# Row table of the attention layer stored tile by tile on two queues, one extra gather ahead of it, scores repeated from three bf16 parts

### What is the reference?

```python
N, E, C = 625, 10000, 256            # nodes, edges (sorted by dst), channels
def _L1_gnn_ref(x, edge_index, edge_attr, Wn, bn, We, be, attn):
    h = x @ Wn.T + bn
    e = edge_attr @ We.T + be
    a = leaky_relu(sum((h[src] + e) * attn, axis=-1), 0.01)   # one score per edge
    m = segment_max(a, dst)
    a = exp(a - m[dst])
    a = a / (segment_sum(a, dst)[dst] + 1e-16)
    return relu(segment_sum(h[src] * a[..., None], dst))
# called as: x = x + _L1_gnn_ref(_layernorm(x), edge_index, edge_attr_128, ...)
```

### What was edited?

Lines of the diff for the table, the extra gather and the constants:

```diff
+            for t in range(0, NT, 2):                       # SyncE
+                sp.wait_ge(s("xn_done"), t + 1)
+                sp.dma_start(table[t * TP:(t + 1) * TP, :], nodes[:, t, :]).then_inc(s("table"), 16)
             sp.dma_start(wnT[:, :, :], A["wnT"]...).then_inc(s("w"), 16)
...
             norm_pool(nc, m, pool, st, steps)               # GpSimd
-            pool.wait_ge(s("table"), 32)
+            pool.indirect_dma_start(
+                out=G[:, 0, :], out_offset=None, in_=A["x"],
+                in_offset=bass.IndirectOffsetOnAxis(ap=m.srci[:, 0:1], axis=0),
+            ).then_inc(s("early_rows"), 16)
+            pool.wait_ge(s("early_rows"), 16)
+            pool.wait_ge(s("table"), 16 * NT)
...
-            act.wait_ge(s("xn_done"), NT)                   # ScalarE's queue
-            start_bands(act, table.rearrange("(t p) c -> p t c", p=TP), nodes[:, :, :], s("table"))
+            for t in range(1, NT, 2):
+                act.wait_ge(s("xn_done"), t + 1)
+                act.dma_start(table[t * TP:(t + 1) * TP, :], nodes[:, t, :]).then_inc(s("table"), 16)
...
-            steps.settle()                                  # VectorE, before the node scores
+            steps(nc.vector.tensor_copy(unit[:, :], m.ident[0:TP, 0:TP]))
+            steps(nc.vector.tensor_scalar(seat[:, 0:1], m.pcol[0:3 * HE, :], float(HE), float(-HE), ALU.is_ge, ALU.mult))
+            steps.do(nc.vector.tensor_scalar(seat[:, 1:2], m.pcol[0:3 * HE, :], float(2 * HE), float(-HE), ALU.is_ge, ALU.mult))
+            steps.do(nc.vector.tensor_tensor(seat[:, 0:1], seat[:, 0:1], seat[:, 1:2], ALU.add))
+            steps.do(nc.vector.tensor_tensor(seat[:, 0:1], seat[:, 0:1], m.pcol[0:3 * HE, :], ALU.add))
+            steps.do(nc.vector.tensor_scalar(pick3[:, :], m.iota[0:3 * HE, 0:HE], seat[:, 0:1], None, ALU.is_equal), s("consts"))
```

Lines for the scores (HE is 40; `thirds`, `at`, `pick3` and `unit` are bf16):

```diff
+            words = [word_of(dve, m.words2, c) for c in range(E // CH)]
             picked("src", 0, 1)
...
-            steps.do(nc.vector.scalar_tensor_tensor(a[:, :], got[:, :], 0.01, got[:, :], ALU.mult, ALU.max), s("a"))
-            dve.wait_ge(s("a_turned"), 1)
-            steps(nc.vector.tensor_copy(at[:, :], m.ps[0:ET, 2, 0:TP]), s("at"))
+            steps.do(nc.vector.scalar_tensor_tensor(a[:, :], got[:, :], 0.01, got[:, :], ALU.mult, ALU.max))
+            halves, left = a[:, :].rearrange("p (h e) -> p h e", h=2), got[:, :].rearrange("p (h e) -> p h e", h=2)
+            steps.do(nc.vector.tensor_copy(thirds[:, :, 0, :], halves))
+            steps.do(nc.vector.tensor_tensor(left, halves, thirds[:, :, 0, :], ALU.subtract))
+            steps.do(nc.vector.tensor_copy(thirds[:, :, 1, :], left))
+            steps.do(nc.vector.tensor_tensor(thirds[:, :, 2, :], left, thirds[:, :, 1, :], ALU.subtract), s("a"))
+            dve.wait_ge(s("a_turned"), 2)
+            steps(nc.vector.tensor_copy(at[:, :, :], m.ps[0:3 * HE, 2, 0:2 * TP].rearrange("p (h n) -> p h n", h=2)), s("at"))
...
-                word = word_of(dve, m.words2, c)
+                word = words[c]
...
-            nc.tensor.transpose(m.ps[0:ET, 2, 0:TP], a[:, :], m.ident[0:TP, 0:TP]).then_inc(s("a_turned"), 1)
+            pe.wait_ge(s("consts"), 1)
+            for v in range(2):
+                nc.tensor.matmul(m.ps[0:3 * HE, 2, v * TP:(v + 1) * TP], thirds[:, v, :, :].rearrange("p j e -> p (j e)"),
+                                 unit[:, :], start=True, stop=True).then_inc(s("a_turned"), 1)
...
                     ins = nc.tensor.matmul(arow[c % 3][:, u // 4, u % 4 * TP:(u % 4 + 1) * TP],
-                                           m.ident[0:ET, e:e + 1].to_broadcast([ET, TP]), at[:, :], start=True, stop=True)
+                                           pick3[:, e % HE:e % HE + 1].to_broadcast([3 * HE, TP]), at[:, e // HE, :],
+                                           start=True, stop=True)
```

More of the change, by code:

```diff
@@ L1023, in l1_gnn @@
         w = sb("w", [TP, ET])
-        at = sb("at", [ET, TP])
+        HE = ET // 2
+        thirds = sb("thirds", [TP, 2, 3, HE], BF16)
+        at = sb("at", [3 * HE, 2, TP], BF16)
+        pick3 = sb("pick3", [3 * HE, HE], BF16)
+        seat = sb("seat", [3 * HE, 2])
+        unit = sb("unit", [TP, TP], BF16)
         dcol = sb("dcol", [TP, 8])
```

### Where does the old version spend its time?

How to read it: one execution, slowest core, us unless ns; L and a number is a source line. 1 busy time by engine, 2 the same in 40 slices (tenths; PEclk the granted TensorE clock), 3 DMA queues, 4 the chain that set the end, 5 groups by cost and what they waited for, 6 DMA issues and landing times. The chain is left out here.

```text
span 915.7 us, 11725 instructions
## 1 busy us (share of the span) xinstructions
PE 725.0 (79%) x3152; PEld 499.2 (55%) x3153; DVE 427.5 (47%) x1192; ACT 197.4 (22%) x426; POOL 275.6 (30%) x247
## 2 busy tenths in 40 slices
PE   4889989898269377579869999785448997678977
PEld 2554434376248277557647777553347775443354
DVE  6867957562587745343332111614521115645410
ACT  4730000032122000056423444010012221101120
POOL 3888884000100288788240000101022216100000
PEclk8989999989569655579879999897569995798958
DMA  5979997099038233333121210100659972000001
GB/s 126 182 235 200 178 194 145 2 161 174 3 118 175 58 83 86 84 86 81 37 81 55 62 57 23 30 1 20 231 159 298 286 231 63 24 1 0 1 0 29
DMA packets 68705, 92.87 MB, mean 101 GB/s; under 512 B 23998, under 2 KB 53829, under 8 KB 67697
## 3 DMA queue, kind: packets, MB, share of 16 engines
q1 hardware_dynamic: 41710, 58.39, 26.4%
q0 software_dynamic: 22912, 26.42, 12.3%
q10 hardware_dynamic: 4026, 7.36, 2.4%
HBM read 83.71 MB, written 8.26 MB: 100 GB/s over the span
## 5 line engine op out<-in xcount | busy, mean ns | idle before, releaser
L1056 POOL DMA_INDIRECT l1g_G<-l_nodes,srci x80 | 101.7, 1271 | 30.4 <-issue 24.1
L564 PE MATMUL ps<-l0e_msg,l0e_oh 125*125 125x512 f32 x192 | 89.7, 614 | 3.0 <-DVE l0e_msg L494 2.5
L564 PEld LDWEIGHTS ps<-l0e_msg,l0e_oh 125*125 125x125 f32 x192 | 35.2, 192 | 48.0 <-issue 48.0
L1211 PE MATMUL ps<-l1g_wg,er_flat 125*125 125x257 f32 x192 | 49.7, 406 | 8.9 <-ACT l1g_wg L1075 6.1
L1342 DVE SCALAR_TENSOR_TENSOR l1f_acc<-ps,l1f_gate,l1f_acc 125x256 f32<-125x256 f32 x40 | 19.4, 484 | 73.6 <-PE ps L1314 73.6
L1331 ACT ACTIVATE l1f_h<-ps,l1f_coefs 128x313 f32<-128x313 f32 (+1 forms) x64 | 39.2, 613 | 57.8 <-PE ps L1318 57.8
L363 POOL DMA_INDIRECT mask_s<-l_nodes,srci x32 | 43.6, 1362 | 9.7 <-issue 9.7
L1211 PEld LDWEIGHTS ps<-l1g_wg,er_flat 125*125 125x125 f32 x192 | 36.1, 197 | 15.5 <-issue 10.0
L1770 POOL DMA_INDIRECT l2f_xb<-l_nodes,l2f_who_i x18 | 17.2, 955 | 87.5 <-PE ps L1965 59.8
L1976 PE MATMUL ps<-l2f_xT,l2f_w 128*128 128x128 f32 x272 | 35.8, 288 | 4.5 <-issue 2.8
L1199 PE MATMUL ps<-l1g_at,ident 80*125 80x125 f32 x160 | 34.8, 420 | 5.2 <-DVE l1g_tick L1144 4.7
(11 more groups left out here) (500 smaller groups left out, 1401.1 us busy)
## 6 DMA issues: line engine op xcount, KB each, us to landing
l2f_w<-in_l2f_w SPq DMA_DIRECT2D x34, 512.0 KB, 5.0
er_flat<-in_edge_attr SPq DMA_DIRECT2D x20, 480.0 KB
l1f_w<-in_l1f_w SPq DMA_DIRECT2D x24, 256.0 KB, 2.7
er_flat<-in_edge_attr SPq DMA_DIRECT2D x4, 1200.0 KB
er_flat<-end_rows SPq DMA_DIRECT2D x2, 2343.8 KB
l_results<-l2f_empty SPq DMA_DIRECT2D x1, 3328.0 KB, 14.1
mask_s<-end_rows SPq DMA_DIRECT2D x1, 2343.8 KB
l_results<-l2f_yb ACTq DMA_DIRECT2D x17, 128.0 KB, 4.7
```

The lines of the kernel that those rows point to most:

```text
L564: nc.tensor.matmul(m.ps[0:TP, bass.ds(tile, 1), :].rearrange("p b c -> p (b c)"), oh[b][:, u, k * TP:(k + 1) * TP], msg[b][:, u, :, :].rea ...
L1056: pool.indirect_dma_start(out=G[:, e, :], out_offset=None, in_=table, in_offset=bass.IndirectOffsetOnAxis(ap=m.srci[:, e:e + 1], axis=0),) ...
L1211: nc.tensor.matmul(m.ps[0:TP, bass.ds(tile, 1), 0:C + 1].rearrange("p b c -> p (b c)"), oh[:, h, u, k * TP:(k + 1) * TP], wg[h][:, u, :], ...
```

### How long did it take before?

| what | value |
|---|---|
| median of 3 runs | 918.96 us (917.11 to 932.89) |
| profiled execution's own time | 917.52 us |
| its span | 915.7 us |
| PE busy / granted clock over the span | 725.0 us (79%) / 0.838 |
| DVE, ACT, POOL busy | 427.5, 197.4, 275.6 us |
| the 80 gathers of the layer (POOL, line 1056) | 101.7 us busy, mean 1271 ns, 30.4 us idle before them |
| the 160 score-repeating matmuls (PE, line 1199) | 34.8 us busy, mean 420 ns |
| the summing loop's matmuls (PE, line 1211) | 49.7 us busy in 192 |

### What happened to the run time?

New time over old: 1.0059, so slower.

The changed kernel took 928.19 us (median of 22 runs, 924.01 to 930.14). On the same chips the kernel before took 923.09 us (22 runs), so the ratio is 1.0059 with a 95% interval of 1.0040 to 1.0078: slower by about 5.4 us, where a gain of 2.1 us was forecast. The profiled execution took 930.14 us by its own time.

A forecast was written before the change was run, and what follows sets the result against it. Two paths, GpSimd's gathers and VectorE's scores, end almost together, so the shorter gain counts: gathers 2.1 us, scores about 4; 918.96 - 2.1 = 916.9 us. Stated: 916.7 us, range 913.0 to 919.8, within 2% at 0.98.

The forecast's parts named there:

- the chain of 80 gathers: GpSimd's gathers of table rows into the summing loop: claimed to move up by 2.1 us, the shorter of two gains.
- the score path: VectorE's path into the summing loop: claimed to gain about 4 us, more than the gathers.
- bf16 repeats: VectorE's wait for the fp32 repeats, 4.8 us, was to shrink to about 1 us with one bf16 pass.
- the words: Words loaded ahead on VectorE: estimated to take 2 to 3 us out of the ten chunks.
- the constants, the splits: Six constant and four splitting steps on VectorE, 0.17 us or a little more each, set against the gain: about 2 us.
- the surplus: Score gain beyond the gathers' gain: ScalarE would wait some 3 us for the last landing instead of 1.28, losing it there.
- The sum's main term: Unread gather on GpSimd pays the long first gather early; first real one takes 1.2 us, moving the chain up 2.1 us.
- The row table: Table stored tile by tile: should be there by about 317.0 us, as its two large transfers took 4.6 us from 312.70.
- strongest way to the other side: Unread gather lands later than 5.8 us, sharing queues with the table's tiles: chain held 3 us more, 920 us; no chance given.

### Why was the prediction wrong?

**What was right.** Two paths run through the layer, the chain of 80 gathers and the score path (VectorE's edge scores), and the end sees the slower. The score path was to gain about 4 us by bf16 repeats and control words loaded ahead, and did gain 5.2: exp of the scores came 76.96 us after the normalised rows instead of 82.20. The size is in part luck: the words were priced at 2 to 3 us, but the ten chunks became 6.3 us shorter (44.9 to 38.6), most of it idle time in front of their first operations, which fell from 9.4 us to 3.3; and the path reached the first chunk 1 us later than before, by the constants, the splits and the loading of the words. It was also right that the gathers would not let this gain through.

**Main cause: a surplus that was taken for free and is not.** The prediction said that ScalarE would wait some 3 us for the last landing and that the surplus "is lost there". ScalarE waited 4.18 us, and the surplus was not lost but turned into a cost: held back, the same score part shows no cost. The scores came 5.2 us too early for rows that came no earlier, so TensorE stopped in front of the last groups (4.90 and 2.17 us idle; 0.97 before), its clock fell (a granted share of 0.54 in the first of the two groups, 1.00 before), and eight matmuls took 3.68 and 2.86 us instead of 2.00. With the score part alone in the kernel the time was already 1.0077 of before (1.0035 to 1.0118), where the whole change has 1.0059; with the same part held back by 5.9 us of idle work it was 0.9993 (0.9961 to 1.0026). That pair of runs shows that the early finish of the scores carries the cost. That the clock is how it costs is argued, not shown: the single traces have 3.3 us more in the layer with the score part alone and 2.2 with it held back, a difference of 1.0 us where the ratios differ by 0.8%, over 7 us, and the plain medians by 0.25%; and with the tile stores alone, the scores as late as before, the trace has a slow last group and a layer 4.0 us longer too, while the timed runs have 1.0017 (0.9975 to 1.0060).

**The sum's main term had the wrong mechanism.** The forecast gain of 2.1 us came from one step: a gather whose rows nobody reads was to go ahead and take the long first 3.15 us upon itself. But a gather is not slow for being first. With the unread gather in place and the old table stores the first real one still took 3.08 us; with VectorE's 2.8 us mask operation moved away it took 1.36. It was slow because that operation ran beside it. In the changed kernel it is fast, 1.23 us, only because the table came so late that the mask operation was over.

**The row table was to be there by 317.0 us, and its last signal came at 320.8.** The prediction took the old transfers' 4.6 us for the new ones, one store a tile on two queues. Stores of 125 rows keep the DMA engines at 20 to 30% where the old band of 120 rows keeps them at 80 to 90%: the tile stores alone, in the kernel before, moved the first gather 2.4 us later. The unread gather added 1.2 us with the old stores: 0.35 because VectorE's normalising beside it takes 2.05 us instead of 1.70, 0.6 between the table's last signal and the first real gather. Together the two made 4.3. Less the quicker first gather (1.23 us for 3.15) that put the second gather 2.4 us back, where 2.1 us forward was forecast, and the last rows 3.0 us back; for the chain behind the second gather also ran 1.2 us longer (121.8 us to the start of the last gather, 120.6 before). The prediction's strongest way to the other side was that the unread gather lands later than 5.8 us after its issue, shares the queues with the table's tiles and holds the chain up by 3 us, for 920 us. It did land late, after 7.1 us, but at 318.3, before the table, so it was not what the chain waited for; and in the traces the gathers run on queue 0 and the tile stores on queues 1 and 10. In time this step weighs little: putting the old stores back left the ratio at 1.0062, and the tile stores alone gave 1.0017 (0.9975 to 1.0060).

**The number it started from.** The forecast was taken off the median of three runs, 918.96 us, whose range went from 917.11 to 932.89. The 22 runs give 923.09 for the same kernel. A gain of exactly 2.1 us would have measured 921.0, outside the stated range of 913.0 to 919.8; of the 11.5 us between 928.19 and the forecast 916.7, 4.1 are this.

**The account.** The changed kernel's layer is 4.2 us longer than before's first trace and 4.7 longer than its second: 3.0 to 3.6 by the last rows, the rest in the stretch behind them. The measured 5.4 us has an interval of about 3.7 to 7.2, which holds that. How it divides between late rows and early scores is not settled: the traces give the larger part to the rows, the timed runs to the scores. Nor is it settled that all of it lies in the layer: a later graph layer took 50.6 us in one trace of the unchanged kernel and 61.1 in the other, 61.1 in the only trace of the changed one, and whether the change makes the long form more frequent was not tested.

### What carries over to other kernels?

Before shortening a path, ask what its consumer does with the lead: if another path sets the end, the lead turns into gaps in front of TensorE, and here two groups behind such gaps ran largely at the lower clock. Where two paths end together, shorten the one that ends last first, or both. A long instruction (3.15 us beside 1.23 for its fellows) should be looked at for what runs beside it on other engines before it is put down to being first, and a transfer cut in pieces should be checked for how many DMA engines each piece keeps busy. A forecast of a fifth of a per cent needs a baseline known better than that: three runs that spread over 15.8 us do not give one.

### What did the runs show of the hardware?

- A gather instruction on GpSimd is drawn out by VectorE's `tensor_scalar` of 125x10000 fp16 to bf16: the first real gather took 3.08 to 3.21 us in the five traces where the two overlap and 1.23 to 1.36 in the three where they do not, while VectorE's operation took 2.81 us in all eight. Even a gather that started 0.03 us ahead of that operation took 3.21 us. The other way round, VectorE's normalising of the rows took 2.05 us beside the unread gather and 1.70 or 1.71 without, in eight traces.
- Five stores of 125 rows of 1 KB landed later, though issued 1.3 us earlier, than one store of 120 and one of 5 partitions with the same bytes: the last signal came 8.4 against 6.1 us after the rows' start, with a load of 256 KB running in their middle.
- The granted clock is not a matter of idle gaps alone. After 1.81 us of waiting the last group ran at a granted clock of 1.00 in one kernel (2.00 us), after 1.84 us at 0.56 in another (3.40 us). In the later graph layer it averaged 0.56 and 0.58 over 15 us in which TensorE was busy for 14.20, and 1.00 over 13 us of that layer in another execution of the same code; the layer took 61.1 and 50.6 us. The Trainium skill, "TensorE: Matmul & The Clock Gate", Part 1, has the gate at half rate by default and released by activity; the slow last groups behind idle time agree with it, the busy stretch near half clock does not.
